# A decoder layer on one core: y gated chunk by chunk, relays behind the next issue, scores behind the output projection

### What does this kernel compute?

```python
x = x + mamba(layernorm(x))          # state-space branch, 1024 channels, 16 states
x = x + cross_attention(layernorm(x), ctx, ctx, pos, mask)   # 32 heads, 8 k/v heads, rotary
x = x + experts(layernorm(x))        # top 16 of 64 low-rank experts

# inside mamba, for each state n and channel d, along the 64 tokens t:
h[t] = exp(dt[t] * A[d, n]) * h[t - 1] + dt[t] * B[t, n] * x[t, d]
ys[t, d] = sum over n of h[t] * C[t, n]
y = (ys + D * xc) * silu(z)          # the gate
out = y @ out_proj_w.T               # the output projection
```

### What was edited?

Each two tiles of y are gated once their own chunk's sum is there. GpSimd's loop issues a chunk's sum first and relays the landing of the chunk two before it afterwards (before, two landings were relayed after every second issue). In the last block the scores of p = 0, too, follow both halves of the output projection; v has two buffers (the second in `k2T`), its load waits for an earlier pair, and the loops over jj of SyncE and TensorE are unrolled there.

```diff
--- before.py
+++ after.py
@@ -225,6 +225,8 @@
             at = min(9 + g, NS - 1)
             return first_unit[at] + 2 + (g - (at - 9)) + 1
 
+        last_v = [vt[:, :, :], k2T[:, :].rearrange("p (t d) -> p t d", d=D)]
+
         inputs = [x[:, :, :].rearrange("p a t -> p (a t)") for x in (qp, qr)]
 
         def stage(name, per):
@@ -245,7 +247,7 @@
         s_wb = [sem(f"wb_loaded{p}") for p in range(2)]
         s_k1 = sem("k_loaded")
         s_kr = sem("k_halves_loaded")
-        s_vt = sem("v_loaded")
+        s_vt = [sem(f"v_loaded{n}") for n in range(2)]
         s_ewk = sem("early_wk_loaded")
         s_ewv = [sem(f"early_wv_loaded{n}") for n in range(4)]
         s_ectx = [sem(f"early_ctx_loaded{n}") for n in range(2)]
@@ -514,6 +516,10 @@
                         eng.dma_start(kr[h * 64:(h + 1) * 64, :], kscr[b, g, (1 - h) * 64:(2 - h) * 64, :]).then_inc(
                             s_kr, 16)
 
+                def load_last_v(g):
+
+                    eng.dma_start(last_v[g % 2], vscr[g].rearrange("p (t d) -> p t d", d=D)).then_inc(s_vt[g % 2], 16)
+
                 def load_bc(n):
 
                     eng.wait_ge(hcd.sem, hcd.upto(0, NCH * (n - 1) - 1))
@@ -555,19 +561,23 @@
                     if attn and not (tail and p == 1):
 
                         load_wb_j(i, jj, p + 1, a["wo"][jj * 2 + (1 + p)])
-                    if not mamba and not tail and p == 1:
-
-                        eng.wait_ge(pvd.sem, pvd.upto(blk, 1) + jj * 2)
-                        hold(eng)
-                        eng.dma_start(vt[:, :, :], vscr[jj + 1].rearrange("p (t d) -> p t d", d=D)).then_inc(s_vt, 16)
                     if mamba and not tail:
 
                         eng.wait_ge(hcd.sem, hcd.upto(i, NCH * (p + 1) - 1) + jj * (2 * NCH))
                         eng.dma_start(bc[:, p, :, :], scr[i, :, jj * 2 + (2 + p), :].partition_broadcast(P)).then_inc(
                             s_bc[p], 16)
 
-                if attn:
+                if mamba and attn:
                     steps(eng, step)
+                elif attn:
+                    for jj in range(NS // 2):
+                        for p in range(2):
+                            step(jj, p, jj == NS // 2 - 1)
+                        if jj < NS // 2 - 1:
+
+                            if jj >= 1:
+                                eng.wait_ge(pvd.sem, pvd.upto(blk, 2 * jj - 1))
+                            load_last_v(jj + 1)
                 else:
                     for n in range(2, NS):
                         load_bc(n)
@@ -605,7 +615,7 @@
                         eng.dma_start(wv[:, :, :], a["wv"][0]).then_inc(s_wv, 16)
                     else:
                         eng.wait_ge(pvd.sem, pvd.upto(i, -1))
-                        eng.dma_start(vt[:, :, :], vscr[0].rearrange("p (t d) -> p t d", d=D)).then_inc(s_vt, 16)
+                        load_last_v(0)
 
                     eng.wait_ge(srd.sem, srd.upto(i, -1))
                     hold(eng)
@@ -683,17 +693,22 @@
                     if not (tail and p == 1):
                         split_wo(jj, p + 1)
 
-                def sum_y(jj, p, tail):
+                def landed(jj, p, c):
+
+                    eng.wait_ge(s_y[c], (i - (c == 0)) * (16 * NS) + jj * 32 + (16 * p + 16))
+                    eng.sem_inc(yad.sem, 1)
+
+                def sum_y(jj, p, first=False, last=False):
 
                     for c in range(NCH):
                         eng.wait_ge(hcd.sem, hcd.upto(i, NCH * p + c) + jj * (2 * NCH))
                         hold(eng)
                         G.dma_start(xc[:, 2 * c:2 * c + 2, :], hs[:, c, :].rearrange("p (d t) -> p d t", t=T),
                                     accum_op=ALU.add).then_inc(s_y[c], 16)
-                        if c % 2 == 1:
-                            for d in (c - 1, c):
-                                eng.wait_ge(s_y[d], (i - (d == 0)) * (16 * NS) + jj * 32 + (16 * p + 16))
-                                eng.sem_inc(yad.sem, 1)
+                        if c >= 2:
+                            landed(jj, p, c - 2)
+                        elif not first:
+                            landed(jj - 1 if p == 0 else jj, 1 - p, c + 2)
 
                 def begin_sum(k, at):
 
@@ -738,7 +753,15 @@
                     hold(eng)
                     eng.wait_ge(y0r.sem, y0r.upto(i, NCH - 1))
                     hold(eng)
-                    steps(eng, sum_y)
+                    sum_y(0, 0, first=True)
+                    sum_y(0, 1)
+                    with eng.Fori(1, NS // 2 - 1) as jj:
+                        sum_y(jj, 0)
+                        sum_y(jj, 1)
+                    sum_y(NS // 2 - 1, 0)
+                    sum_y(NS // 2 - 1, 1, last=True)
+                    for c in (2, 3):
+                        landed(NS // 2 - 1, 1, c)
                 if not mamba:
 
                     eng.wait_ge(yad.sem, yad.upto(i - 1, NS * NCH - 1))
@@ -1292,14 +1315,17 @@
                 else:
                     steps(eng, step)
                 if mamba:
-                    eng.wait_ge(yad.sem, yad.upto(i, NS * NCH - 1))
                     eng.wait_ge(szr.sem, szr.upto(i, DT_TILES - 1))
-                    if not attn:
-                        eng.wait_ge(s_ysum, NS)
-                        for s in range(2):
-                            V.tensor_tensor(xc[:, s, :], xc[:, s, :], acc[:, s, :], ALU.add).then_inc(s_yps, 1)
-                        eng.wait_ge(s_yps, 2)
                     for s in range(DT_TILES):
+                        if attn and s % 2 == 0:
+                            eng.wait_ge(yad.sem, yad.upto(i, (NS - 1) * NCH + s // 2))
+                        elif s >= 2 and s % 2 == 0:
+                            eng.wait_ge(s_y[s // 2], 16 * NS)
+                        elif not attn and s == 0:
+                            eng.wait_ge(s_ysum, NS)
+                            for d in range(2):
+                                V.tensor_tensor(xc[:, d, :], xc[:, d, :], acc[:, d, :], ALU.add).then_inc(s_yps, 1)
+                            eng.wait_ge(s_yps, 2)
                         V.tensor_tensor(xc[:, s, :], xc[:, s, :], silu_z(s), ALU.mult).then_inc(yr.sem, 1)
                 if mamba:
 
@@ -1517,12 +1543,13 @@
                     if mamba:
                         eng.wait_ge(vrdy.sem, vrdy.upto(blk, 0) + jj)
                     else:
-                        eng.wait_ge(s_vt, jj * 16 + 16)
-
+                        eng.wait_ge(s_vt[jj % 2], 16 * (jj // 2) + 16)
+
+                    v = vt[:, :, :] if mamba else last_v[jj % 2]
                     for t in range(TT):
                         for b in range(2):
                             rows = slice(b * SEQ, (b + 1) * SEQ)
-                            ins = M.matmul(pk[:, b, t * P:(t + 1) * P], vt[rows, t, :], pz[rows, t, :], start=True,
+                            ins = M.matmul(pk[:, b, t * P:(t + 1) * P], v[rows, t, :], pz[rows, t, :], start=True,
                                            stop=True)
                     ins.then_inc(pvd.sem, 1)
 
@@ -1563,7 +1590,7 @@
                     if not first:
                         project_o(jj, p - 1, 0, False)
 
-                    late = not mamba and p == 1
+                    late = not mamba
                     if not last and not late:
                         scores(jj, p + 1)
                     if not first:
@@ -1683,9 +1710,14 @@
                     for t in range(TT):
                         M.matmul(acc[:, t, :], zeros[:, 0:P], zeros[:, :], start=True, stop=False)
                     step(0, 1, False)
-                    with eng.Fori(1, NS // 2 - 1) as jj:
-                        step(jj, 0, False)
-                        step(jj, 1, False)
+                    if mamba:
+                        with eng.Fori(1, NS // 2 - 1) as jj:
+                            step(jj, 0, False)
+                            step(jj, 1, False)
+                    else:
+                        for jj in range(1, NS // 2 - 1):
+                            step(jj, 0, False)
+                            step(jj, 1, False)
                     step(NS // 2 - 1, 0, True)
                     step(NS // 2 - 1, 1, True)
                 if mamba:
```

### What did one profiled run look like?

One profiled execution on the slowest core, in us unless ns is written; L12 is line 12 of the kernel. 1 busy time (PEld: TensorE's weight loads), 2 busy tenths in 40 slices (PEclk: granted clock), 3 DMA queues, 4 the chain that ended last, 5 costly groups with the idle time before them and its releaser, 6 DMA issues.

```text
span 2485.0 us, 27336 instructions
## 1 busy us (share of the span) xinstructions
PE 2139.0 (86%) x8248; PEld 1222.2 (49%) x8248; DVE 1798.4 (72%) x1801; ACT 1060.5 (43%) x2613; POOL 591.1 (24%) x405
## 2 busy tenths in 40 slices
PE   6777869989999889989999689989999695888887
PEld 2232543446555434455565344455555344666663
DVE  3599984399999953499999863599999833444433
ACT  2644432555565412555555412565655302322220
POOL 0099961001111110011111110011111115445430
PEclk9898989899999999899999999899999897888888
DMA  1478991257877732257878722367878613211210
GB/s 60 170 166 193 221 231 58 77 142 179 186 173 186 155 110 85 103 131 179 189 179 187 156 79 80 111 138 179 181 179 188 135 60 102 73 67 46 93 47 17
DMA packets 110065, 328.86 MB, mean 132 GB/s; under 512 B 12944, under 2 KB 13072, under 8 KB 107568
## 3 DMA queue, kind: packets, MB, share of 16 engines
q0 software_dynamic: 35328, 127.94, 27.2%
q1 hardware_dynamic: 68912, 189.58, 24.0%
q10 hardware_dynamic: 5760, 10.49, 1.1%
HBM read 183.00 MB, written 14.94 MB: 80 GB/s over the span
## 4 chain that ended last, share of the span: by engine, by line
DVE 41%; PE 31%; issue 17%; DMA 6%; ACT 3%; POOL 1%; DVEq 1%; SPq 0%; POOLq 0%; ACTq 0%
DVE hs L1107 13%; DMA xc<-hs 5%; PE acc L1417 5%; DVE hs L1114 4%; DVE hs L1098 4%; PE pq L1462 4%; DVE hs L1277 4%; PE pq L1700 3%; PE pq L1500 3%; PE pk L1700 2%; DVE qr L1144 2%; PE pq L1470 2%; PE acc L1628 2%; DVE sc L1164 1%; DVE qr L1120 1%
## 5 line engine op out<-in xcount | busy, mean ns | idle before, releaser
L691 POOL DMA_DIRECT2D xc<-hs x192 | 167.4, 948 | 1300.8 <-DVE hs L1114 766.8
L1107 DVE TENSOR_TENSOR_SCAN hs<-dA,hs 128x1024 f32<-128x1024 f32 x192 | 429.2, 2279 | 0.0
L1470 PE MATMUL pq<-qT,wa 128*128 128x512 f32 x768 | 355.2, 617 | 8.4 <-DVE sc L1164 8.4
L865 ACT ACTIVATE dA<-dt,aneg 128x504 f32<-128x504 f32 x384 | 253.5, 707 | 249.1 <-DVE hs L1107 248.9
L1549 PE MATMUL acc<-wb,oT 128*128 128x512 f32 x768 | 351.6, 602 | 3.6 <-ACT oT L853 3.6
L1114 DVE TENSOR_TENSOR hs<-hs,bc 128x1024 f32<-128x1024 f32 x256 | 308.6, 1207 | 2.2
L830 ACT ACTIVATE pr<-sc,mx 128x64 f32<-128x64 f32 x512 | 170.7, 335 | 276.7 <-DVE mx L1170 276.7
L1500 PE MATMUL pq<-kT,qp 128*128 128x64 f32 x1024 | 207.2, 311 | 75.3 <-DVE qp L1123 39.6
L1417 PE MATMUL acc<-xnT,wa 128*128 128x512 f32 x512 | 229.3, 601 | 10.3 <-PE acc L1417 4.4
L1470 PEld LDWEIGHTS pq<-qT,wa 128*128 128x128 f32 x768 | 147.1, 197 | 183.2 <-issue 173.0
L1098 DVE TENSOR_TENSOR hs<-u,bc 128x1024 f32<-128x1024 f32 x192 | 226.1, 1221 | 5.9 <-ACT xc L953 5.9
(11 more groups left out here) (198 smaller groups left out, 3386.9 us busy)
## 6 DMA issues: line engine op xcount, KB each, us to landing
xc<-hs POOLq DMA_DIRECT2D x240, 512.0 KB, 6.5
bc<-bc_rows SPq DMA_DIRECT2D x64, 512.0 KB, 6.9
wa<-in_wq SPq DMA_DIRECT2D x64, 512.0 KB, 7.5
wb<-in_wo SPq DMA_DIRECT2D x64, 512.0 KB, 4.1
wa<-in_wx SPq DMA_DIRECT2D x16, 512.0 KB, 3.9
wa<-in_wz SPq DMA_DIRECT2D x16, 512.0 KB, 5.2
wb<-in_ow SPq DMA_DIRECT2D x16, 512.0 KB, 4.4
k<-k_rows SPq DMA_DIRECT2D x32, 256.0 KB, 10.8
```

Of the source, the lines that this page charges most:

```text
L865: ins = S.activation(to[:, :, 1:SEQ], dt[:, s, :].rearrange("p (b t) -> p b t", t=SEQ)[:, :, 1:SEQ], ACT.Exp, scale=aneg[:, s, bass.ds(jj ...
L1107: V.tensor_tensor_scan(out=hs[:, c, :], data0=dA[:, c % 2, :], data1=hs[:, c, :], initial=0.0, op0=ALU.mult, op1=ALU.add).then_inc(scd.sem, 1)
L1470: ins = M.matmul(pq[:, h, :], wa4(p)[:, k, h * P:(h + 1) * P], qT[:, k, :], start=(k == 0), stop=(k == KE - 1))
```

### How long did it take before?

| | us |
|---|---|
| runs | 2485.35 median (2478.88 to 2488.55, 3 runs) |
| profiled execution | 2487.15 |
| its span | 2485.0 |
| TensorE matmul busy | 2139.0 (86%) |
| VectorE busy | 1798.4 (72%) |
| ScalarE busy | 1060.5 (43%) |
| GpSimd busy | 591.1 (24%) |

### What did the forecast say?

TensorE was taken to end both deciding stretches, the state-space block ends and the attention-only last block. 2485 - 40 (gate) - 34 (scores) + 3 (relays) = 2414 us, with 2394 to 2446 in 8 of 10 cases.

### What happened to the run time?

Run time went down by 3.5%.

| | before | after |
|---|---|---|
| median of the runs, us | 2486.95 (4 runs, 2478.88 to 2489.68) | 2400.93 (4 runs, 2392.87 to 2406.28) |
| ratio | 1 | 0.9648 (95% interval 0.9626 to 0.9671) |
| span of the profiled execution, us | 2485.0 | 2396.3 |
| TensorE matmul busy, us | 2139.0 | 2107.1 |
| granted clock over the span | 0.926 | 0.942 |

The change saves 86.0 us by the medians and 88.7 us between the two profiled spans. Of these, 26.8 us are there when block 3's state-space branch ends (2011.7 against 1984.9), and 61.9 us come in the last stage.

What follows compares the result with a forecast made beforehand.

Steps and rivals of the forecast that it cites:

- 40 us from the gate: Ends of state-space blocks: gating by chunk starts the output projection earlier, 11 us in each attention block, 7 in the first.
- 34 us from the scores: Last block: six steps with p = 0 each gain 5.7 us, from a filled wait and regained clock.
- 3 us lost to the relays: A relay now stands behind the next issue, 0.87 us each; 3 us added over 48 steps.
- the second half of the output projection fills the wait for the rotated q: Last block, p = 0: some 2.8 us of matmuls fill a 2.83 us wait; some 3.4 us of clock return.
- The wait for k at p = 1 stays: Last block, steps with p = 1: TensorE's wait for k was claimed to remain, with no gain counted.
- a second buffer for v removes no wait of TensorE: Last block: double-buffering v was claimed to remove no TensorE wait, with no gain counted.
- 11 us for each of three blocks from the gate by chunk: State-space ends of the three blocks with attention: early sums release half the gate, saving 11 us each.
- The rival: Each of four relays per step holds VectorE for a whole issue: 167 us lost, 2578 us total; slower given 0.03.

### Why was the prediction right in its direction and size, and wrong in both of its terms?

Forecast were 2414 us, as a sum of 40 us from the gate, 34 us from the scores, and 3 us lost to the relays. Measured were 2400.93 us. The total lay in the range partly by luck: the term of the gate was too large, by 8 us in the profile of the change, and that of the last block 28 us too small.

**The main cause is the place of the scores in the last block.** With the scores of p = 0 alone put back between the halves of the output projection, the kernel took 2452.5 us, and its last stage, attention and experts of block 3 alone, 463.1 us, against 411.4 us with the whole change and 473.4 us before. That line is worth 51.7 of the 61.9 us that the last stage gained. From the first turning of the probabilities to the last, which leaves out a stretch that varies by 5 us from profile to profile, the gain is 58.8 us: 48.4 by that line, 8.2 by the second buffer for v (4.0 when the scores are already moved), and 2.1 that stay when scores and v are both as before and only the loops are unrolled. Each of these times is that of one profiled execution.

**Right: in a step p = 0 the second half of the output projection fills the wait for the rotated q, and clock comes back with it.** The six steps fell from 129.3 to 89.9 us, 6.6 us each, where the sum had 5.7. The sum took the wait from one row, 2.83 us, and that was the shortest of the six: they were 4.59, 4.88, 2.83, 4.23, 3.07 and 3.37 us. In the other five the multiplication by sin ahead of the scores took 1.46 to 3.27 us, where it took 1.21 us ahead of the shortest. The line itself gives 4.9 of the 6.6 us (119.0 to 89.9 us over six steps).

**Wrong: "The wait for k at p = 1 stays".** The steps p = 1 were put down as unchanged, and they gained 19.4 us (133.2 to 113.7). This was the failed step in the last block. The rotation on VectorE that these scores wait for ran beside GpSimd's split of wq, and both read SBUF. The old order held back the second half of the output projection, and so the moment at which GpSimd may split wo, and behind it wq. With the scores of p = 0 in their old place the split of wo began 6.4 us before the next turning, and with them moved 8.8 us before it; in the old order the split of wq then fell on the rotation, and the multiplication by sin took 2.07 us beside it. With the splits cut to 8 columns, and the scores where they were before, it took 1.22 us, the wait for k fell from 3.82 to 2.12 us, and the six steps p = 1 from 133.1 to 116.3 us. Moving the scores had much the same effect with full splits: a wait of 2.44 us and 113.7 us. The row was in the trace before, with the shortest, the median and the longest of the multiplication in ns:

```profile
L1120 DVE TENSOR_TENSOR qr<-qr,sinT x16: 1214/2046/3269, 2075.6 to 2395.2; 128x1024 f32<-128x1024 f32 x16
```

I had read the wait as one of TensorE's order alone. The page "SBUF — State Buffer" of the Trainium skill says in "SBUF: two separate sides" that a VectorE operation with two SBUF inputs and a GpSimd operation that reads SBUF take one port pair in turn, each for its whole length. For the second split of a weight, which itself has two inputs, the trace agrees: with the scores put back, the stretched multiplication started at 2155.78, the split ended at 2156.78, and the multiplication at 2157.85, 1.07 us later, and in the kernel before it ended 1.08 or 1.09 us behind that split in all twelve cases where the two met. The multiplication by cos, whose q comes from PSUM, took 1.23 us beside the same split. For the first split, with one input, the whole length does not come out, as far as the profile times GpSimd: the multiplication of k by cos was held too (1.52 us against 0.69), but it ended at 2160.62, 1.19 us before the split did, and the next operation with two SBUF inputs ran beside the rest of the split in its usual 0.68 us. The measurement decides here: that split held VectorE for a part of its length only.

**Wrong: "a second buffer for v removes no wait of TensorE".** With v back in one buffer and the scores moved, TensorE waited 1.74 and 1.71 us for the rotated q in two steps p = 0, where it waits 0.02 us or less with two, and the steps together took 4.0 us longer. The load of wq stood behind that of v; GpSimd waited 5.94 us for it, and its split of wq ran into the rotation, in which one addition then took 3.22 us instead of 1.22.

**Wrong in size: 11 us for each of three blocks from the gate by chunk.** The mechanism was as forecast: four tiles are gated at once, and TensorE's wait ahead of the output projection fell from 11.37 to 0.30 us in block 3. There the stretch from the last product with C to the last addition fell by 12.7 us. In blocks 1 and 2 it fell by 5.1 and 9.6 us, and in block 0 by 4.7 instead of 7. In all, 32 us stood for 40. Two things were missed. The wait that vanished was not 11 us everywhere: it was 12.75 us in block 2 but only 8.51 us in block 1, as the trace before shows:

```profile
879.87 3.78 PE L1700 MATMUL pq<-wb,xc 128*128 128x512 f32 x4 [8.51 <-DVE xc L1303]
```

And TensorE, now some 12 us early, caught up with its own weights: it waited 0.90 and 4.17 us for them in block 1 and 3.69 us in block 2, and matmuls behind a wait ran at the lower clock (four took 3.78 us behind the longest of these waits and 1.96 us behind the shortest). I had looked at the weights of block 0 alone. With the remaining weight loads issued ahead of those of the next block, the waits were gone, and the stretches were 32.9 and 33.2 us instead of 38.9 and 37.7. Part of the shortfall belongs to this one profile: in four other kernels with the same gate and relays the four stretches fell by 36.5 to 38.6 us in all. No run put the gate back alone.

**Right, but for no good reason: 3 us lost in the scans.** The scans of the three stages were 2.9 us longer in the changed kernel, and 1.7 to 7.2 us longer in five others with the same relays. Putting the relays back in their old order did not change the time (ratio 0.9643 against 0.9648), and the scans were still 4.7 us longer than before (346.6, 343.3 and 344.3 us, against 343.1 each). So the new order of the relays, for which the 3 us were put down, is not shown to cost them, and what does stays open. The rival, in which each relay holds VectorE for an issue, for 167 us, did not occur.

### What carries over to other kernels?

When TensorE waits for a chain on another engine, compare the longest and the shortest time of each operation in that chain: an operation with two SBUF inputs that takes 1.2 us here and 2 us there runs beside GpSimd, and a change of TensorE's order that frees GpSimd earlier may remove that as well. When a wait recurs, take its cost from all of its occurrences and not from one row: the six waits for q were 2.83 to 4.88 us, and those ahead of the output projection 8.51 to 14.29 us. When a wait is opened that had hidden the loading of weights, check in each block whether the weights now come in time, and which loads stand in front of them. A sum that meets the measured time is not shown to be right until its terms are taken apart: here one was up to 8 us too high and the other 28 us too low.

### What did the runs show of the hardware?

Waits of nearly equal length did not cost the same clock. Three steps p = 1 of the changed kernel, the 16 score matmuls behind the wait for k:

```profile
2159.79 1.97 PE L1526 MATMUL pq<-kT,qp 128*128 128x64 f32 x16 [2.44 <-DVE kT L1146]
...
2225.66 2.57 PE L1526 MATMUL pq<-kT,qp 128*128 128x64 f32 x16 [2.32 <-DVE kT L1146]
...
2260.95 3.63 PE L1526 MATMUL pq<-kT,qp 128*128 128x64 f32 x16 [2.43 <-DVE kT L1146]
```

The first ran at the full clock (granted 1.00 over these matmuls), the third at the lower of the two levels (0.51), and the second fell on the way (0.73). The six steps p = 1 accordingly took 17.4 to 20.2 us with the same work and waits of 2.32 to 2.44 us. In the kernel before, the waits for k of 3.7 to 4.2 us were followed by scores at the lower clock (3.67 or 3.68 us each), so a wait cut from 3.8 to 2.4 us can give back more than its 1.4 us: the six waits for k fell by 8.5 us in all and the six steps by 19.4 us. The page "TensorE: Matmul & The Clock Gate" of the Trainium skill says, under "What's actually happening", that the activity window of the clock gate is free-running and does not reset when the kernel starts. That equal waits fall differently agrees with it; no run here shows the window itself.

GpSimd is held up as well: the high split of wo, 2.77 us alone, took 3.27 us when it was issued 0.65 us before the end of a VectorE addition with two SBUF inputs.
